# Both turns of the expert stage moved from TensorE to DMA transposes issued by SyncE, with deeper rings

### Which function is being tuned?

```python
xn = _layernorm(x, axis=-1)
x = x + _L0_attn_ref(xn, ...) + _L0_ffn_ref(xn, ...)

# in _L0_ffn_ref: x [4096, 256]; w1, w3 [8, 512, 256]; w2 [8, 256, 512]
logits = jnp.einsum('th,eh->te', x, gate_w)
multiplier, top2_idx = _routing(logits)            # TOP_K = 2
for e in range(NUM_EXPERTS):
    w_e = jnp.sum(multiplier * (top2_idx == e), axis=-1)
    h = jax.nn.silu(x @ w1[e].T) * (x @ w3[e].T)
    out = out + w_e[:, None] * (h @ w2[e].T)
```

### What was edited?

Neither turn uses TensorE any more. ScalarE and VectorE split the gathered rows first, from SBUF, into the two halves of one tile of 128x512 f16, and SyncE turns it with one DMA transpose, SBUF to SBUF; the same is done with hh, in one tile of 128x1024 f16. The split tiles, their turned forms and four more gather buffers lie where the weights of the first half were. The rings are longer: 8 gather buffers, 4 of each kind of turned tile, 4 PSUM banks for the down product; gathers run ten tiles ahead of the adds, up four ahead of down. The first four tiles are split and turned before the first half ends, and the marks that an expert's weights have landed are given by GpSimd instead of SyncE.

```diff
-XR, YR = 4, 8
-AHEAD, LEAD = 7, 4
+XR, YR, HR, GR = 4, 8, 4, 8
+AHEAD, LEAD = 10, 4
...
+        xs = [tensor_at(f"xs{v}", [P, 2 * H], F16, whi_at + v * 4 * H) for v in range(XR)]
+        xt = [tensor_at(f"xt{v}", [P, 2 * HC, P], F16, wlo_at + v * 4 * H) for v in range(XR)]
+        xg += [tensor_at(f"xg{4 + v}", [P, H], F32, (whi_at, wlo_at)[v // 2] + (XR + v % 2) * 4 * H) for v in range(4)]
...
+        hs = [tensor(f"hs{u}", [P, 2 * F], F16) for u in range(2)]
+        htr = [tensor(f"htr{v}", [P, 2 * (F // P), P], F16) for v in range(HR)]
...
         @block.sync
+            def turn_slots(i):
+
+                sp.wait_ge(*e_xlo.at(i + 1))
+                need(sp, e_up, i - XR + 1)
+                sp.dma_start_transpose(out=xt[i % XR][:], in_=xs[i % XR][:]).then_inc(*e_xt[i % XR].one)
+
+            def turn_hidden(i):
+                sp.wait_ge(*e_hlo.at(i + 1))
+                need(sp, e_dn, i - HR + 1)
+                sp.dma_start_transpose(out=htr[i % HR][:], in_=hs[i % 2][:]).then_inc(*e_ht[i % HR].one)
+
+            for i in range(XR):
+                turn_slots(i)
             sp.wait_ge(*w_st.at(2 * E))
             for e in range(EARLY, E):
                 load_expert(e)
-            landed(1)
             mix_io(NB + 1)
+            for i in range(NT):
+                turn_hidden(i)
+                if i + XR < NT:
+                    turn_slots(i + XR)
...
         @block.gpsimd
             def gather_slots(i):
-                pool.wait_ge(*e_xtp.at(i - XR + 1))
-                pool.indirect_dma_start(out=xg[i % XR][:], out_offset=None, in_=xn_d,
-                                        in_offset=rows_of(slot_from, i)).then_inc(*e_g[i % XR].one)
+                if i == 4:
+                    pool.wait_ge(*m_r.at(NB))
+                need(pool, e_xlo, i - GR + 1)
+                pool.indirect_dma_start(out=xg[i % GR][:], out_offset=None, in_=xn_d,
+                                        in_offset=rows_of(slot_from, i)).then_inc(*e_g[i % GR].one)
...
+            for e in range(E):
+                pool.wait_ge(*e_w[e].at(2))
+                pool.sem_inc(e_here.sem, 1)
...
         @block.scalar
+            def x_act(i):
+
+                act.wait_ge(*e_g[i % GR].at(i // GR + 1))
+                if i >= XR:
+                    act.wait_ge(*e_xt[i % XR].at(i // XR))
+                act.activation(xs[i % XR][:, 0:H], xg[i % GR][:], ACT.Copy, scale=XS).then_inc(*e_xhi.one)
...
+            def hidden_act(i):
+
+                act.wait_ge(*e_h.at(i + 1))
+                if i >= 2:
+                    act.wait_ge(*e_ht[(i - 2) % HR].at((i - 2) // HR + 1))
+                act.activation(hs[i % 2][:, 0:F], hh[i % 2][:], ACT.Copy).then_inc(*e_hhi.one)
...
+            for i in range(NT + LEAD):
+                if i >= LEAD:
+                    y_act(i - LEAD)
+                if i < NT:
+                    silu_act(i)
+                if i + XR < NT:
+                    x_act(i + XR)
+                if i < NT:
+                    hidden_act(i)
...
         @block.vector
+            for i in range(NT):
+                hidden_dve(i)
+                if i + XR < NT:
+                    x_dve(i + XR)
+                hidden_low(i)
...
         @block.tensor
-            def turn_slots(i, v):
-                r = v % XR
-                pe.wait_ge(*e_g[r].at(i // XR + 1 if isinstance(i, int) else (i - v) // XR + v // XR + 1))
-                pe.wait_ge(*e_xtlo.at(i))
-                for c in range(HC):
-                    last = pe.transpose(ps[:, 6, c * P:(c + 1) * P], xg[r][:, c * P:(c + 1) * P], id32[:])
-                last.then_inc(*e_xtp.one)
...
-            def turn_hidden(i, v):
-                u = v % 2
-                pe.wait_ge(*e_h.at(i + 1))
-                pe.wait_ge(*e_htlo.at(i - 1))
-                for k in range(F // P):
-                    last = pe.transpose(ps[:, HT[u], k * P:(k + 1) * P], hh[u][:, k * P:(k + 1) * P], id32[:])
-                last.then_inc(*e_htp.one)
...
+            def down(i, v, off):
+
+                pe.wait_ge(*e_ht[v % HR].at(arrived(HR, i, v)))
+                pe.wait_ge(*e_y.at(i - 3))
...
             def step_pe(i, v, left, check=False):
                 off_down = weights_of(i)
-                if left >= 3:
-                    off_up, need = weights_of(i + 3), needed_by(i + 3) if check else None
-                if left >= 4:
-                    turn_slots(i + 4, v + 4)
+                if left >= LEAD:
+                    off_up, need = weights_of(i + LEAD), needed_by(i + LEAD) if check else None
                 down(i, v, off_down)
-                if left >= 1:
-                    turn_hidden(i + 1, v + 1)
-                if left >= 3:
-                    up(i + 3, v + 3, off_up, need)
+                if left >= LEAD:
+                    up(i + LEAD, v + LEAD, off_up, need)
```

More of the change, by code:

```diff
@@ L141, in build @@
         xg_at = here()
-        xg = [tensor(f"xg{v}", [P, H], F32) for v in range(XR)]
+        xg = [tensor(f"xg{v}", [P, H], F32) for v in range(4)]
         logit = tensor_at("logit", [P, NJ, E], F32, xg_at)
@@ L180, in build @@
         whi = tensor("whi", [P, WSPLIT], F32R)
+        wlo_at = here()
         wlo = tensor("wlo", [P, WSPLIT], F32R)
@@ L199, in build @@
         place[0] = late
-        xthi = [tensor(f"xthi{u}", [P, H], F16) for u in range(2)]
-        xtlo = [tensor(f"xtlo{u}", [P, H], F16) for u in range(2)]
+        xs = [tensor_at(f"xs{v}", [P, 2 * H], F16, whi_at + v * 4 * H) for v in range(XR)]
+        xt = [tensor_at(f"xt{v}", [P, 2 * HC, P], F16, wlo_at + v * 4 * H) for v in range(XR)]
+        xg += [tensor_at(f"xg{4 + v}", [P, H], F32, (whi_at, wlo_at)[v // 2] + (XR + v % 2) * 4 * H) for v in range(4)]
+        assert (XR + 2) * H <= WO and len(xg) == GR
         sa = [tensor(f"sa{u}", [P, F], F32) for u in range(2)]
         hh = [tensor(f"hh{u}", [P, F], F32) for u in range(2)]
-        hthi = [tensor(f"hthi{u}", [P, F], F16) for u in range(2)]
-        htlo = [tensor(f"htlo{u}", [P, F], F16) for u in range(2)]
+        hs = [tensor(f"hs{u}", [P, 2 * F], F16) for u in range(2)]
+        htr = [tensor(f"htr{v}", [P, 2 * (F // P), P], F16) for v in range(HR)]
         yb = [tensor(f"yb{v}", [P, H], F32) for v in range(YR)]
@@ L275, in build @@
         e_here = Signal("e_here")
[L276 to L279, removed]
+        e_g = [D(f"e_g{v}") for v in range(GR)]
+        e_xhi, e_xlo = Signal("e_xhi"), Signal("e_xlo")
+        e_xt = [D(f"e_xt{v}") for v in range(XR)]
+        e_up = Signal("e_up")
         e_sa = Signal("e_sa")
         e_h = Signal("e_h", 2)
[L282 to L286, removed]
+        e_hhi, e_hlo = Signal("e_hhi"), Signal("e_hlo")
+        e_ht = [D(f"e_ht{v}") for v in range(HR)]
+        e_dn = Signal("e_dn")
+        e_y = Signal("e_y", 4)
+        UP = ((2, 3), (4, 5))
+        DOWN = (6, 7, 0, 1)
         e_add = [D(f"e_add{k}") for k in range(2)]
@@ L415, in _ @@
                 load_expert(e)
-            landed(1)
             mix_io(NB + 1)
-            for e in range(2, E):
-                landed(e)
+            for i in range(NT):
+                turn_hidden(i)
+                if i + XR < NT:
+                    turn_slots(i + XR)
         @block.gpsimd
@@ L555, in _ @@
         def _(act):
-            credit(act, e_hthi)
+            credit(act, e_y)
             def weights_high(i):
@@ L827, in _ @@
                     expert_high(e, 2)
+                if p == NB:
+                    for i in range(XR):
+                        x_act(i)
                 if p == NB - 2:
@@ L840, in _ @@
                     receptance(n)
-            def x_act(i, v):
-                u = v % 2
[L845 to L850, removed]
-                act.wait_ge(*e_up.at(i + 1))
-                act.wait_ge(*e_h.at(i - 1))
-                act.activation(sa[u][:], ps[:, 3 - 2 * u, :], ACT.Silu,
-                               scale=unx[:, bass.ds(i, 1)]).then_inc(*e_sa.one)
@@ L856, in hidden_act, with silu_act @@
[L856 to L862, removed]
+            def silu_act(i):
+                act.wait_ge(*e_up.at(i + 1))
+                need(act, e_h, i - 1)
+                act.activation(sa[i % 2][:], ps[:, UP[i % 2][0], :], ACT.Silu, scale=unx[:, i:i + 1]).then_inc(*e_sa.one)
@@ L864, in y_act @@
+            def hidden_act(i):
[3 more added lines that the diff above has]
+                act.activation(hs[i % 2][:, 0:F], hh[i % 2][:], ACT.Copy).then_inc(*e_hhi.one)
+            def y_act(i):
                 act.wait_ge(*e_dn.at(i + 1))
                 act.wait_ge(*e_added.at(i - YR + 1))
-                act.activation(yb[v][:], ps[:, 7, 0:H], ACT.Copy, scale=uny[:, bass.ds(i, 1)]).then_inc(*e_y.one)
@@ L868, in step_act @@
-            def step_act(i, v, left):
-                if left >= 4:
-                    x_act(i + 4, v + 4)
-                y_act(i, v)
-                if left >= 1:
-                    hidden_act(i + 1, v + 1)
```

(84 more changed lines are left out.)

### Where does the old version spend its time?

The page is one execution under the profiler, slowest core; times in us unless marked ns, Lnnn a source line. Parts: engine busy times, 40 slices in busy tenths (PEclk is TensorE's granted clock), DMA queues, the critical chain, the costliest instruction groups (busy, mean ns, idle before and its releaser), DMA issues.

```text
span 752.4 us, 12838 instructions
## 1 busy us (share of the span) xinstructions
PE 708.2 (94%) x3700; PEld 474.3 (63%) x3701; DVE 431.7 (57%) x761; ACT 387.3 (51%) x617; POOL 304.7 (41%) x293
## 2 busy tenths in 40 slices
PE   2899999999999999999997999999999999999991
PEld 2555767667677776757663566666666666666661
DVE  6899698677878578684942343433334334333330
ACT  3666775847768473764451344444444444444440
POOL 6342000000047776722001355555555555555532
PEclk9899999999999999999999999999999999999998
DMA  8634015051330605142399533333333333333431
GB/s 320 231 104 150 1 32 208 18 195 57 119 133 14 239 2 196 57 171 85 122 363 367 166 59 59 63 57 56 56 56 57 61 56 63 56 56 56 56 41 22
DMA packets 42837, 80.54 MB, mean 107 GB/s; under 512 B 5968, under 2 KB 34896, under 8 KB 41520
## 3 DMA queue, kind: packets, MB, share of 16 engines
q1 hardware_dynamic: 26832, 61.23, 22.1%
q0 software_dynamic: 15680, 18.69, 15.6%
q10 hardware_dynamic: 288, 0.15, 0.1%
HBM read 49.51 MB, written 30.55 MB: 106 GB/s over the span
## 4 chain that ended last, share of the span: by engine, by line
PE 79%; DMA 8%; DVE 4%; ACT 4%; issue 4%; POOL 1%; POOLq 0%; ACTq 0%; DVEq 0%
PE ps L1459 21%; PE ps L1696 21%; PE ps L1556 13%; PE ps L1716 10%; DMA out<-yb,slot_to 7%; PE ps L1515 4%; PE ps L1706 3%; PE ps L1421 2%; PE ps L1468 2%; PE ps L1566 1%; PE ps L1437 1%; DVE flo L1076 1%; PE ps L1535 1%; ACT ht L629 1%; DVE dif L1063 0%
## 5 line engine op out<-in xcount | busy, mean ns | idle before, releaser
L536 POOL DMA_INDIRECT out<-yb,slot_to x71 | 112.6, 1585 | 134.5 <-DMA out<-yb,slot_to 114.6
L1696 PE MATMUL ps<-ew,xthi 128*128 x568 | 147.0, 382 | 2.1 <-DVE xtlo L1240 1.3
L1384 DVE SCALAR_TENSOR_TENSOR hh<-ps,gsc,sa 128x512 f32<-128x512 f32 x71 | 53.3, 751 | 155.4 <-ACT sa L853 155.4
L853 ACT ACTIVATE sa<-ps,unx 128x512 f32<-128x512 f32 x71 | 48.8, 688 | 149.6 <-PE ps L1696 149.6
L1556 PE MATMUL ps<-sk,wval 128*128 128x512 f32 x256 | 114.9, 592 | 0.0
L521 POOL DMA_INDIRECT xg<-xn_scratch,slot_from x71 | 70.0, 985 | 81.4 <-PE ps L1468 61.4
L1716 PE MATMUL ps<-ew,hthi 128*128 x568 | 97.0, 273 | 3.0 <-DVE htlo L1391 3.0
L1696 PEld LDWEIGHTS ps<-ew,xthi 128*128 128x128 f16 x568 | 55.8, 98 | 54.2 <-issue 3.9
L493 POOL DMA_INDIRECT slot_scratch<-pay,slot x64 | 78.4, 1225 | 23.7 <-issue 19.5
L1696 PE MATMUL ps<-ew,xtlo 128*128 x284 | 85.0, 381 | 0.0
L1556 PEld LDWEIGHTS ps<-sk,wval 128*128 128x128 f32 x256 | 47.7, 190 | 49.0 <-issue 46.0
(11 more groups left out here) (192 smaller groups left out, 1224.6 us busy)
## 6 DMA issues: line engine op xcount, KB each, us to landing
stage<-wexp_in SPq DMA_DIRECT2D x8, 1536.0 KB, 9.7
ew<-ew_scratch SPq DMA_DIRECT2D x16, 768.0 KB, 10.7
ew_scratch<-ehi SPq DMA_DIRECT2D x8, 768.0 KB, 6.0
ew_scratch<-elo SPq DMA_DIRECT2D x8, 768.0 KB, 7.4
x<-x_in SPq DMA_DIRECT2D x8, 512.0 KB, 6.5
xx<-x_in SPq DMA_DIRECT2D x8, 512.0 KB, 4.0
out<-xx SPq DMA_DIRECT2D x8, 512.0 KB, 3.0
xn_scratch<-xq SPq DMA_DIRECT2D x6, 512.0 KB, 3.1
```

What stands on the lines that cost most here:

```text
L536: pool.indirect_dma_start(out=out, out_offset=rows_of(slot_to, i), in_=yb[i % YR][:], in_offset=None, compute_op=ALU.add).then_inc(*e_add[ ...
L853: act.activation(sa[u][:], ps[:, 3 - 2 * u, :], ACT.Silu, scale=unx[:, bass.ds(i, 1)]).then_inc(*e_sa.one)
L1384: dve.scalar_tensor_tensor(hh[u][:], ps[:, 4 - 2 * u, :], gsc[:, bass.ds(i, 1)], sa[u][:], ALU.mult, ALU.mult).then_inc(*e_h.one)
L1696: last = pe.matmul(ps[:, bank, :], t[u][:, c * P:(c + 1) * P], ew[:, bass.ds(off + (part + w + c * F), F)], start=(c == 0 and n == 0), sto ...
```

### How long did it take before?

| | before |
|---|---|
| median of 3 runs | 756.27 us (754.39 to 756.64) |
| the profiled execution | 754.25 us, span 752.4 us |
| granted TensorE clock, mean | 0.988 |
| PE busy | 708.2 us, 94% of the span |
| DVE, ACT, POOL busy | 431.7, 387.3, 304.7 us |
| PE in the chain of waits that ended last | 79% |
| DMA in that chain | 8%, of which the adds of yb to the output 7% |

### What was expected?

The prediction took TensorE to bound the expert stage, busy 100 of 100 us. From 756.3 us it took 47 for the turns and gave back 5, forecasting 714 us, range 702 to 800 us.

### What happened to the run time?

Run time went down by 3.6%.

The changed kernel takes 728.12 us (726.75 to 730.14, 4 runs) against 755.49 us before (4 runs): a ratio of 0.964, 95% interval 0.9609 to 0.967, 27.4 us faster. The profiled execution took 730.14 us, with a span of 728.3 us.

A forecast was written before the change was run, and what follows sets the result against it.

The forecast's parts named there:

- the turns lay on the path: Expert stage, TensorE: both turns, 0.66 us of 4.56 us a tile, all on the bounding path; 3.90 us remain.
- 174 GB/s or better: DMA engines, expert stage: transposes of 393 kB a tile must fit in 2.26 us; above 135 GB/s for any gain.
- The way to the other side: Expert stage DMA: transposes at 100 GB/s take 3.93 us, a tile 5.57, kernel near 828 us; chance of slower 0.34.
- 47 us for the turns: Expert stage, TensorE: taking out both turns, 0.66 us a tile over 71 tiles, saves 47 us.
- gave back 5 us: Expert stage: about 5 us lost to serial adds behind the last used slot and to later-landing adds and gathers.
- the latency for covered by the rings: Expert stage transposes: their latency is hidden by the rings, with up four tiles ahead; no cost given.

### Why the forecast had the direction right and the gain too large

**What made the kernel faster.** TensorE bounds the expert stage before and after, and the change took its six transposes a tile (the turns) away. Per tile it fell from 4.56 us of work to 3.90 us. With six dead transposes put back on TensorE, and everything else of the change kept, the kernel took 760.34 us instead of 728.12: all of the gain, and more, hangs on them. This step of the forecast was right: the turns lay on the path, worth 0.66 us a tile.

**The transposes fit beside the gathers and adds.** The forecast worked out that they must move at 174 GB/s or better to hide behind 3.90 us. They did: 387 kB a tile in 2.2 us of all 16 engines, 175 GB/s, while gathers and adds filled nearly all the rest (DMA share 0.99 from 500 to 600 us). That this is so close to 174 confirms no limit, since the packet times in it stretch: with a third of the up products left out, the same transposes took 64.0% of the same 200 us instead of 55.5%, at a pace of 3.96 us a tile instead of 3.98. The Trainium skill, "DMA: Bandwidth & Descriptors", section "Latency and other measured facts", gives 261 GB/s as the effective bandwidth of a transposing DMA with a non-contiguous middle dimension, and about 350 to 400 in the contiguous case; this case's transposes, from SBUF to SBUF, stay below either, and the measurement decides. The way to the other side, with 100 GB/s and 828 us, did not come.

**A full DMA is not a bound here.** A share of 0.99 looks like a floor. Without any DMA transpose (products fed with unturned tiles) the share was 0.41 and the pace 4.01 us a tile, against 3.98 with them. Cutting a third of the up products left the pace at 3.96 us, which fitted a DMA floor; leaving out the transposes as well still gave 3.91. What lies there is, by the trace, TensorE's own queue: between two tiles it loads two weight offsets into registers, about 1.6 us in which only the products in flight keep the array busy. No run took these loads away, so this cause is read and not shown.

**The terms that were mis-sized.** The forecast took 47 us for the turns (71 tiles times 0.66) and gave back 5 us in all for late landings and for the serial adds at the end; net 42 us. Of the 24.1 us that the profiled executions differ by (the medians differ by 27.4), the stretch from the first to the last finished tile gained 37.2 us, and 13.1 us were given back, 6.9 us at the start and 6.2 us at the end. So both terms were mis-sized, and both the same way: the turns brought 9.8 us less than 47, and the give-back of 5 us came to 13.1.

- The start, which the forecast didn't price; it took the latency for covered by the rings. The first transposed tile, issued behind the loads of the expert weights in the one queue, took 12.95 us to land; the first transpose of a hidden tile (hh, the input of the down product) took 6.74 us more, and the first down product started at 428.10 us instead of about 422. Without transposes the first tile was done at 423.1 us instead of 430.6, and the kernel took 721.75 us, 6.4 us less. Issuing the first four transposes ahead of two experts' loads did not help (730.05 us): the first up started at 408.73 us instead of 412.94, but the loads then stood before the hidden tiles' transposes.
- The end. The last tiles lie behind the last used slot, and their adds all go to one set of spare rows; each waits for the one before, and they start 4.4 to 5.1 us apart. Before, tiles came 4.56 us apart and the last three 3.4 us, and this cost little. Most of the 6.2 us does not come from the faster pace: with dead transposes back on TensorE the pace was 4.56 us again, and the span still ended 16.7 us behind the last tile, 4.1 us more than before. There the last four tiles came 1.9 to 2.4 us apart, since the last downs have no up product between them and no longer wait for TensorE's own turns, and the adds fell behind this burst. The other 2.1 us come with the faster pace, as far as these two kernels tell. With two sets of spare rows, so that they need not wait, the kernel took 719.57 us, 8.6 us less than the changed kernel.
- From the first to the last tile the kernel gained 37.2 us and not 47. The steady pace fell by 0.58 us a tile (4.56 to 3.98) and not 0.66: once in eight tiles TensorE now has a gap (0.39 us at 561.45 us) in which the profile shows nothing that it waited for, and a slower down product behind it, where before it had no such gap. And the first nine intervals between down products, 428.10 to 469.76 us, took 4.63 us each, no better than before. They are slow without transposes too (38.97 us for nine of them, 4.33 each), so only part of that is the transposes'. What makes up the rest was not tried by a run.

For that rest the trace of the changed kernel has a candidate. In its first eight tiles TensorE's queue loads one register more a tile than later, the mark that an expert's weights have landed; four such loads come ahead of them, and after 460.5 us there is none. The kernel before loads it too, but its longer work a tile showed no gap.

```profile
L1673 PEldq TENSOR_LOAD <-tile_need x12: 298/354/1237, 409.0 to 460.5; - x12
```

### What carries over to other kernels?

When work leaves the bounding engine, price the two ends of the stage by themselves: a transfer that used to be engine work now stands in a queue behind whatever was issued before it, and a serial chain that kept up with the old pace, or with the old order of the last tiles, becomes the end of the program. A DMA share near 1.00 does not say that DMA bounds: take the traffic away and see whether the pace moves. And a kernel that lands on a rival's number has not shown its cause; here only the removal of the second suspect told that something else held the pace.

### What did the runs show of the hardware that was not expected?

- DMA transposes from SBUF to SBUF of 128x512 and 128x1024 in f16 move in small packets: of the 78952 packets of their queue in 200 us, 19.41 MB in all, each has 246 bytes in the mean, and the queue still keeps 175 GB/s beside 9495 packets of gathers and adds. Adds beside them land nearly as fast as before: 3.9 us in the median with the transposes and the dead turns on TensorE, where those of the kernel before took 3.8 us; of the changed kernel's own, the four issued from 685.37 us on took 3.86, 3.88, 3.79 and 4.92 us.
- The DMA share adds up packet times and can pass 1: for the same transposes, gathers and adds at nearly the same pace (3.98 and 3.96 us a tile) it read 0.99 in the changed kernel and 1.11 with a third of the up products left out.
- TensorE's instruction queue can be a limit of its own, as far as a trace tells. With 3.04 us of products a tile, no DMA transposes and no wait recorded before its products, the pace stayed at 3.91 us, and between two tiles the queue was at work on register loads for about 1.6 us; no run without these loads was made.
